# Rearranging side rounds between the pair rounds of a pipelined attention

### What does this kernel compute?

```python
x = x + attn_a(layernorm(x))   # crossed and shifted scores, causal, biases
x = x + ffn(layernorm(x))      # softmax router, top 2 of 8 experts
x = x + attn_b(layernorm(x))   # causal window of 128
x = x + ffn(layernorm(x))

def attn(x):                   # common core of both
    q, k, v = heads(x @ Wq), heads(x @ Wk), heads(x @ Wv)
    p = softmax(q @ k.T + mask)
    return (p @ v) @ Wo
def route(x):
    probs = softmax(x @ router)
    return top_k(probs, 2)
```

### Which lines change?

Slots are counted from one here, from zero in the code. The stack rounds move from slots 1 and 2 of the step to slot 4 of the step before and slot 1; the q/k product from slot 3 to slot 2; the v product from slot 4 to slot 3; the router's transposes from slot 4 to slot 2 of the next step. In slot 1 the product with V (pv_round) now comes ahead of the stack round. ScalarE's copies and VectorE's split and norm follow their producers; the exponential of slot 2 comes ahead of the copy of y; in slot 4 VectorE normalises between the narrow and the wide maximum.

```diff
--- before.py
+++ after.py
@@ -739,36 +739,35 @@
                     if live(b):
                         exp(b, 0)
                     if live(b + 2):
-                        copy_stacks(b + 2, 0, (k + 2) % SPAN)
+                        copy_stacks(b + 2, 1, (k + 2) % SPAN)
 
                     if live(b - 1):
                         copy_pv(b - 1)
+                    if live(b):
+                        exp(b, 1)
                     if live(b - 2):
                         copy_y(b - 2)
-                    if live(b):
-                        exp(b, 1)
-                    if live(b + 2):
-                        copy_stacks(b + 2, 1, (k + 2) % SPAN)
+                    if e and live(b - 3):
+                        copy_xrT(b - 3)
+                    if live(b + 3):
+                        copy_qk(b + 3)
 
                     if live(b + 4):
                         copy_xnT(b + 4, k)
                     if live(b):
                         exp(b, 2)
                     if live(b + 1):
+                        copy_v(b + 1, (k + 1) % 2)
                         copy_negmaxT(b + 1)
                     if e and (live(b - 3) or live(b - 4)):
                         copy_lc(b)
-                    if live(b + 3):
-                        copy_qk(b + 3)
-
-                    if live(b + 1):
-                        copy_v(b + 1, (k + 1) % 2)
+
                     if e and live(b - 3):
                         route_exp(b - 3)
                     if live(b):
                         exp(b, 3)
-                    if e and live(b - 2):
-                        copy_xrT(b - 2)
+                    if live(b + 3):
+                        copy_stacks(b + 3, 0, (k + 3) % SPAN)
 
                 for b in range(-SPAN, NB + 5):
                     step(b, b % SPAN)
@@ -993,15 +992,22 @@
                                                       ALU.subtract, ALU.mult)
                     one.then_inc(a.xn, 1)
 
-                def row_max(n, u):
+                def near_max(n, u):
                     dve.wait_ge(a.max_ps, 4 * n + u + 1)
                     if u == 0 and later(n):
                         dve.wait_ge(a.negmax, n + 3)
                     ps = ps_scores[1]
                     nc.vector.tensor_reduce(negmax[:, 0, u ^ 1, :], ps[:, 0, :].rearrange("p (j k) -> p j k", j=G),
                                             AX.X, ALU.max, negate=True).then_inc(a.max, 1)
-                    nc.vector.tensor_reduce(negmax[:, 1, u, :], ps[:, 1:3, :].rearrange("p a (j k) -> p (a j) k", j=2),
-                                            AX.X, ALU.max, negate=True).then_inc(a.max, 1)
+
+                def wide_max(n, u):
+                    pairs = ps_scores[1][:, 1:3, :].rearrange("p a (j k) -> p (a j) k", j=2)
+                    nc.vector.tensor_reduce(negmax[:, 1, u, :], pairs, AX.X, ALU.max, negate=True
+                                            ).then_inc(a.max, 1)
+
+                def row_max(n, u):
+                    near_max(n, u)
+                    wide_max(n, u)
 
                 def split_qk(n):
 
@@ -1161,19 +1167,21 @@
 
                     if live(b + 2):
                         row_max(b + 2, 0)
-                    if e and live(b - 2):
-                        route_norm(b - 2)
+                    if live(b + 3):
+                        split_qk(b + 3)
                     if e and live(b - 5):
                         stage_rows(b - 5, (k + 1) % 2)
                     if e and live(b - 3):
                         route_z(b - 3)
 
                     if live(b + 2):
-                        row_max(b + 2, 1)
+                        near_max(b + 2, 1)
                     if live(b - 1):
                         normalise(b - 1, (k - 1) % 2)
-                    if live(b + 3):
-                        split_qk(b + 3)
+                    if live(b + 2):
+                        wide_max(b + 2, 1)
+                    if e and live(b - 2):
+                        route_norm(b - 2)
                     if e and live(b - 4):
                         place(b - 4)
 
@@ -1285,12 +1293,12 @@
                 def bank_0_read(b, slot):
 
 
-                    if slot == 0 and e and live(b - 3):
+                    if slot == 0 and live(b + 2):
+                        pe.wait_ge(a.stack, 4 * b + 9)
+                    if slot == 1 and live(b + 2):
+                        pe.wait_ge(a.stack, 4 * b + 11)
+                    if slot == 2 and e and live(b - 3):
                         pe.wait_ge(e.xnT, b - 2)
-                    if slot == 1 and live(b + 2):
-                        pe.wait_ge(a.stack, 4 * b + 9)
-                    if slot == 2 and live(b + 2):
-                        pe.wait_ge(a.stack, 4 * b + 11)
                     if slot == 3 and live(b + 1):
                         pe.wait_ge(a.negmaxT, b + 2)
                     if slot == 3 and e and (live(b - 3) or live(b - 4)):
@@ -1319,11 +1327,11 @@
                     last.then_inc(a.v_ps, 1)
                     return a.v, n + 1
 
-                def stack_round(n, i, free):
+                def stack_round(n, i, b, slot, free):
 
                     wait(free)
                     pe.wait_ge(a.qk_split, 2 * n + 2)
-                    bank_0_free(n - 2, i)
+                    bank_0_free(b, slot)
                     for what in range(2):
                         for kind, part in enumerate((qk_hi, qk_lo)):
                             for odd, ps in enumerate((ps_work, ps_k)):
@@ -1490,26 +1498,30 @@
                 def step(b, k, free):
 
 
-                    free = (a.o, 2 * b - 2) if live(b - 2) else free
                     pair_round(b, 0, k)
                     if live(b - 2):
                         free = oT_round(b - 2, (k - 2) % 2, free)
-                    if live(b + 2):
-                        free = stack_round(b + 2, 0, free)
                     if live(b - 1):
                         pv_round(b - 1, 3, (k - 1) % 2)
+                    if live(b + 2):
+                        free = stack_round(b + 2, 1, b, 0, free)
 
                     pair_round(b, 1, k)
                     if live(b - 2):
                         free = y_round(b - 2, free)
-                    if live(b + 2):
-                        free = stack_round(b + 2, 1, free)
+                    if e and live(b - 3):
+                        bank_0_free(b, 1)
+                        xrT_round(b - 3)
                     if live(b):
                         pv_round(b, 0, k % 2)
+                    if live(b + 3):
+                        free = qk_round(b + 3, (k + 3) % SPAN, free)
 
                     pair_round(b, 2, k)
                     if live(b + 4):
                         free = xnT_round(b + 4, k, free)
+                    if live(b + 1):
+                        free = v_round(b + 1, (k + 1) % SPAN, free)
                     if live(b + 1) or e and (live(b - 3) or live(b - 4)):
                         bank_0_free(b, 2)
                     if e and live(b - 3):
@@ -1518,21 +1530,16 @@
                         counts_round(b - 4)
                     if live(b + 1):
                         negmax_round(b + 1)
-                    if live(b + 3):
-                        free = qk_round(b + 3, (k + 3) % SPAN, free)
                     if live(b):
                         pv_round(b, 1, k % 2)
 
                     pair_round(b, 3, k)
-                    if live(b + 1):
-                        free = v_round(b + 1, (k + 1) % SPAN, free)
-                    if e and live(b - 2):
-                        bank_0_free(b, 3)
-                        xrT_round(b - 2)
                     if live(b - 1):
                         free = heads_round(b - 1, free)
                     if live(b):
                         pv_round(b, 2, k % 2)
+                    if live(b + 3):
+                        free = stack_round(b + 3, 0, b, 3, free)
                     return free
 
                 free = None
```

### What did one profiled run look like?

How to read it: one execution, slowest core, us unless ns; L and a number is a source line. 1 busy time by engine, 2 the same in 40 slices (tenths; PEclk the granted TensorE clock), 3 DMA queues, 4 the chain that set the end, 5 groups by cost and what they waited for, 6 DMA issues and landing times.

```text
span 2312.5 us, 53958 instructions
## 1 busy us (share of the span) xinstructions
PE 1880.2 (81%) x18888; PEld 1413.1 (61%) x18888; DVE 1645.8 (71%) x4757; ACT 1165.2 (50%) x2094; POOL 823.5 (36%) x863
## 2 busy tenths in 40 slices
PE   2888888888883899999268888888888829999990
PEld 1455555555552899999234544555554419999990
DVE  4467778787866677777645677777777667777773
ACT  1455555565542566666125555555555515666650
POOL 0002222232224466666500122222222345666564
PEclk9799999999975999999659999999999959999995
DMA  3000000000001666666500000000000035666757
GB/s 102 2 3 12 17 17 17 17 17 18 17 16 48 225 232 232 231 229 229 169 1 4 5 15 17 17 18 17 14 15 17 17 115 201 229 232 231 231 199 224
DMA packets 127733, 212.07 MB, mean 92 GB/s; under 512 B 16457, under 2 KB 97995, under 8 KB 127179
## 3 DMA queue, kind: packets, MB, share of 16 engines
q1 hardware_dynamic: 109898, 172.74, 23.0%
q0 software_dynamic: 17408, 35.95, 4.6%
q10 hardware_dynamic: 256, 1.07, 0.2%
HBM read 167.49 MB, written 42.24 MB: 91 GB/s over the span
## 4 chain that ended last, share of the span: by engine, by line
PE 37%; issue 23%; POOL 15%; DVE 15%; ACT 6%; DMA 2%; POOLq 0%; SPq 0%; DVEq 0%; ACTq 0%
POOL y_by_token L591 10%; PE ps_scores L1380 6%; DVE negmax L1001 5%; PE ps_scores L1371 4%; PE ps_o L1449 4%; POOL probs L586 4%; PE ps_scores L1416 4%; ACT probs L667 3%; PE ps_scores L1424 3%; DVE negmax L1003 3%; PE ps_scores L1384 2%; PE ps_work L1332 2%; PE ps_o L1452 2%; PE ps_scores L1472 2%; PE ps_work L1310 2%
## 5 line engine op out<-in xcount | busy, mean ns | idle before, releaser
L591 POOL DMA_INDIRECT y_by_token<-probs,y_row x288 | 338.6, 1176 | 164.6 <-POOL probs L586 117.2
L1001 DVE TENSOR_REDUCE negmax<-ps_scores 128x4 f32<-128x512 f32 x256 | 177.0, 691 | 303.8 <-PE ps_scores L1424 302.6
L667 ACT ACTIVATE probs<-ps_scores 128x1536 f32<-128x1536 f32 x256 | 372.1, 1453 | 28.7 <-PE ps_scores L1428 28.7
L631 ACT ACTIVATE gelu<-ps_scores,w 128x256 f32<-128x256 f32 x576 | 241.6, 470 | 247.0 <-PE ps_scores L1217 247.0
L885 DVE SCALAR_TENSOR_TENSOR probs<-ps_scores,w,gelu 128x256 f32<-128x256 f32 x576 | 252.3, 480 | 155.5 <-ACT gelu L631 155.4
L1215 PE MATMUL ps_scores<-moe_hi 128*128 128x256 f32 x1152 | 350.7, 304 | 4.0 <-DVE moe_lo L908 4.0
L548 POOL DMA_INDIRECT x_by_slot<-rows,slot_now x256 | 257.3, 1005 | 270.9 <-DVE rows L1138 203.2
L1217 PE MATMUL ps_scores<-moe_hi,moe_lo 128*128 128x256 f32 x1152 | 326.5, 283 | 0.0
L1216 PE MATMUL ps_scores<-moe_lo,moe_hi 128*128 128x256 f32 x1152 | 326.3, 283 | 0.0
L1003 DVE TENSOR_REDUCE negmax<-ps_scores 128x4 f32<-128x1024 f32 x256 | 310.7, 1214 | 0.0
L1226 PE MATMUL ps_scores<-w,probs 128*128 128x128 f32 x2304 | 304.6, 275 | 2.1 <-DVE probs L885 2.0
(11 more groups left out here) (213 smaller groups left out, 4427.3 us busy)
## 6 DMA issues: line engine op xcount, KB each, us to landing
w<-in_experts SPq DMA_DIRECT2D x144, 836.0 KB, 4.3
x_slots<-x_by_slot SPq DMA_DIRECT2D x144, 130.0 KB, 4.3
w<-y_by_token SPq DMA_DIRECT2D x64, 256.0 KB, 3.6
y_by_token<-probs,y_row POOLq DMA_INDIRECT x288, 3.4
qk_stack<-negmaxT SPq DMA_DIRECT2D x256, 8.0 KB
x_by_slot<-rows,slot_now POOLq DMA_INDIRECT x256, 2.4
out<-x SPq DMA_DIRECT2D x4, 1024.0 KB, 9.6
x_by_slot<-in_no_rows ACTq DMA_DIRECT2D x8, 130.0 KB, 3.4
```

The source lines that it names most:

```text
L591: pool.indirect_dma_start(out=y_by_token, in_=y[:, par, s_, :], in_offset=None, out_offset=bass.IndirectOffsetOnAxis(ap=y_row[:, par, s_:s ...
L667: nc.scalar.activation(probs[:, u % 2, :], scores, ACT.Exp).then_inc(a.exp, 1)
L1001: nc.vector.tensor_reduce(negmax[:, 0, u ^ 1, :], ps[:, 0, :].rearrange("p (j k) -> p j k", j=G), AX.X, ALU.max, negate=True).then_inc(a.m ...
```

### How long did it take before?

| | before |
|---|---|
| median of the runs | 2311.43 us |
| profiled execution, its own time | 2314.31 us |
| its span | 2312.5 us |
| TensorE busy | 1880.2 us (81%) |
| VectorE busy | 1645.8 us (71%) |
| ScalarE busy | 1165.2 us (50%) |
| GpSimd busy | 823.5 us (36%) |

### What was predicted before the run?

TensorE and VectorE, neither full, wait for each other in turn in the attention stages. A gain of 1.0 us a step over 32 batches and two stages, 64 us, less 6 us for the clock, gives 2254 us, range 2215 to 2300.

### Faster or slower?

Faster: a run takes 3.8% less time than it did.

The kernel after takes 2222.91 us (median of 4 runs, 2218.69 to 2227.88) against 2313.51 us before (4 runs). The ratio is 0.9615, with a 95% interval of 0.9586 to 0.9643. That is 91 us, where 57 were forecast.

A forecast was written before the change was run, and what follows sets the result against it.

The forecast's parts named there:

- the 2.7 us a step that VectorE waits: Attention stages: VectorE's wait for scores ahead of its narrow maximum, about 2.7 us a step, taken as all it can give.
- the 0.99 us wait of slot 3's masks: TensorE, slot 3: masks wait 0.99 us for ScalarE's last stack copy; that copy coming a slot earlier removes the wait.
- The wide maximum of slot 4 behind the normalisation: VectorE, slot 4: wide maximum about 0.8 us later, delaying the next wide masks; the earlier pair round pays for most.
- the 0.85 us wait for the narrow maximum: TensorE, slot 1: first stack round waits 0.85 us for the narrow maximum; the product with V now fills that.
- The exponential of slot 2 ahead of the copy of y: ScalarE, slot 2: exponential no longer stands behind the copy of y; named with the 0.99 us wait, no size of its own.
- 1.0 us a step: Attention stages: the gain estimated to be left per step after the longer turn at slot 4's wide maximum.
- 1.84: TensorE, attention steps: the two waits taken out of the order, 1.84 us a step together, below VectorE's 2.7 us.
- the 64 forecast: Both attention stages: 1.0 us a step with 32 batches and two stages, 64 us gained before the clock allowance.
- the clock term: Attention stages: a denser TensorE may lower the granted clock, 0.92 and 0.97 before; 6 us taken off the gain.

### Why was the prediction right in direction, and where it was wrong?

The kernel gained 91 us, from 2313.51 to 2222.91, where 57 were forecast, inside the stated range. The main cause is one pair: the side rounds' new slots, with the normalisation ahead of slot 4's wide maximum on VectorE. With those two alone the kernel took 2219.50 us, all of the gain; with the new slots alone it took 2273.16 us. The other two reorderings cancel: the product with V ahead of the stack round brought 28 us, the exponential ahead of the copy of y lost 31. Which of the moved rounds matters was not taken apart, and the new order on VectorE was not run without the moves; in the kernel before no wait of the stack round's first matmul for the normalised heads shows, so little is expected of it there, but that is not shown.

- **TensorE and VectorE wait for each other in turn, and the gain stays below the 2.7 us a step that VectorE waits.** This held. VectorE waited 28.1 us for scores in 200 us before and 15.3 us after; a step at full clock fell from 18.95 to 18.10 us in stage a and from 20.50 to 19.25 us in stage b. The prediction took stage a's step for both stages.
- **The moves take away the 0.99 us wait of slot 3's masks for the last stack copy.** The wait went, but with the moves alone the step fell by only 0.06 us in stage a, and the kernel took 2273.16 us. The stack round in slot 4 waited 1.27 us for the normalised heads in ps_work (the PSUM tile that the side rounds share) instead. The prediction did not see this new wait.
- **The wide maximum of slot 4 behind the normalisation was counted as a cost, of up to 0.8 us.** This step failed, and in its sign. TensorE's next masks do wait for that maximum now, 0.4 us ahead of slot 1. But putting it back right behind the narrow one made the kernel after 63 us slower, at 2285.49 us. The stack round, not the next masks, was what VectorE held up in that slot: it stands ahead of the masks in TensorE's list and needs the normalisation, and a reduction of 1.21 us stood in the way of 0.77 us of work. The prediction asked what waits for the wide maximum and not what waits for the work behind it.
- **The product with V fills the 0.85 us wait for the narrow maximum.** The wait was filled, worth 0.42 us a step in stage a and 0.53 in stage b: undoing it in the kernel after cost 34 us. The rest became a wait for the wide maximum ahead of slot 2 (0.37 us on the weight load).
- **The exponential of slot 2 ahead of the copy of y was named as a help.** It lost 31 us: with the copy of y first the kernel took 2191.65 us. The later copy moves GpSimd's addition to x from beside a maximum, which reads PSUM, to 0.07 us ahead of a copy within SBUF of 128x32 numbers, and that copy takes 0.68 us instead of 0.18. Without the addition the kernel took 2190.03 us in the same order. In stage a this copy is on the chain from slot 2's maximum to slot 3's and costs 0.49 us a step. In stage b it takes as long (0.67 us), but the chain there runs through TensorE's rounds, whose masks take 0.86 to 1.04 us a slot against 0.54 to 0.61 in stage a at full clock, and the copy is not what ends last. Between these three kernels the long copy and ten steps with a stretch at TensorE's lower clock came and went together, and the stretches are about half of the 31 us.
- **The sum.** 1.0 us a step was close to the measured 0.85 in stage a and 1.25 in stage b at full clock, but by luck, as its parts erred both ways. Measured one on top of the other, in stages a and b, the moves gave 0.06 and 0.26 us a step, the normalisation ahead of the wide maximum 0.87 and 0.44, the product with V 0.41 and 0.53, and the exponential ahead of the copy of y lost 0.49 and nothing. The prediction had a gain of 0.99 for the first, a cost of 0.8, mostly paid for, for the second, a gain of 0.85 for the third and a help of no stated size for the fourth. Its 1.0 does not follow from them either: 1.84 less the full 0.8 is already 1.04. Over 31 steps in each stage the measured steps make 65 us, against the 64 forecast. The forecast left out that the filling of the two pipelines gets shorter too, by 12.1 us, and the ends of the two stages, by about 7, and the clock term had the wrong sign.
- **The lower clock was to take 6 us.** No row gave that figure, and this step failed in its sign. TensorE was busier (84% of the span against 81%), but over the steps of stage a the granted clock was 0.96 against 0.93. In stage a steps with a stretch at the lower clock were more in number and lost less each: ten that lost 16 us in all after (19.69 against 18.10 us), six that lost 23 us before (23.07 against 18.95). Two kernels with the wide maximum late and the copy of y ahead of the exponential showed no such stretch in the middle of stage a, nor did the kernel after without GpSimd's addition; with the wide maximum alone put back ahead of the normalisation nearly every step showed one. Why the order decides this was not tested and stays open.

### What carries over to other kernels?

Moving a round to another slot moves its waits as well: list what it needs there (here the PSUM tile that another engine still reads), and put that engine's short release ahead of its long work. A reordering that looks free on one engine can start a third engine's instruction at a bad moment, so look for small instructions whose duration, not whose idle time, has grown. When several reorderings come together, take them apart: here one let the moves pay, one added, and one took back what the other had added.

### What did the runs show of the hardware?

GpSimd's addition, started first, holds up VectorE's copy within SBUF, and the time shows as the copy's duration. In the kernel after, the addition runs from 396.43 to 397.15 and the copy, started at 396.50, ends at 397.18, right behind it; the addition itself is not lengthened (0.72 us, and 0.73 beside the maximum). The median of that copy was 676 ns with the two meeting, 182 ns before and with the copy of y first, and 181 ns without the addition. The Trainium skill, "SBUF — State Buffer", section "Who interferes with whom", says that the two engines share one port pair, that copies can take it, and that whoever issues first keeps it for the whole instruction. The trace agrees, with the copy ending 0.03 us after the addition that started ahead of it. The same section says that a reduction does not contend on this chip. The trace agrees there too: beside the addition the wide maximum kept its 1.21 us. What was unexpected is that 0.5 us on a copy of 32 numbers a partition was worth 0.49 us on every full-clock step of stage a and nothing on those of stage b.
